# A two-layer graph network on one core: sources gathered from x and normalized on the edge, statistics corrected instead of read again

## What was changed

Block 0's gathers take the source rows of all 200 tiles first, from x itself, and then the destination rows of all tiles, from h. The logits loop of block 0 makes the layer norm of the gathered source rows on VectorE and ScalarE, keeps x + h of them as it goes along (so no row of `table_xt` is gathered any more), and forms for each chunk the row that `gat_base` would have given at the destinations, masked to the last edge of each node. `gat_base` counts statistics of its rows with one more product and one more VectorE operation for each 768 rows; `gat_values` of block 0 counts those of the rows that it scatters. `table_stats` is gone: the coefficients of block 1 come from the statistics of the base, less the masked rows of the base, plus those of the scattered rows. The transposes of `gat_base` go from four PSUM banks to two, those of the logits loop from two to one.

```diff
-                gather_edges(nc, block, held, m, w)
+                gather_edges(nc, block, held, a, m)
...
                 gather_sources(nc, block, held, m, w)
-                table_stats(nc, block, held, m, 1)
-                meet(nc, held, "stats1", block.tensor, block.scalar, block.vector)
                 norm_coefficients(nc, block, held, m, "gn1", m["AB"], a["gn_weight"][1:2, :], a["gn_bias"][1:2, :],
-                                  a["gn_mean_scale"][1:2, :], shift=a["gat_bias"][0:1, :])
+                                  a["gn_mean_scale"][1:2, :], shift=a["gat_bias"][0:1, :], marked=True)
...
@@ gat_base, TensorE and VectorE, each unit
+                pe.wait_ge(counted, USES * i + before(u, 2) + 1 + USES)
+                p, w = (C, TAIL) if tail else (P, W)
+                nc.tensor.matmul(upright_bank[u % 2][0:p, 0:w], m["wmean"][0:p, 0:p], HC[u % 4][0:p, 0:w],
+                                 start=True, stop=True).then_inc(upright, 1)
...
+                        nc.vector.bn_stats(m["stats"][:, bass.ds((2 * i + k) * NB + q, 1), :],
+                                           upright_bank[u % 2][:, 0:W]).then_inc(counted, 1)
...
@@ gather_edges
-            for t in range(c * CT, (c + 1) * CT):
-                for side in range(2):
...
-        pool.wait_ge(m["xt_ready"], 1)
-        more(pool)
...
+        for c in range(NCH + LEAD):
+            if c < NCH:
+                gather(c, 0, a["x"], rows_landed)
+            if c >= LEAD:
+                gather(c - LEAD, 1, m["T"][0], landed)
...
@@ gat_logits, TensorE
                     pe.wait_ge(landed[k], GATHERED * (i // 2 + 1))
-                    if i >= 2:
-                        pe.wait_ge(hidden, 2 * (i - 1))
+                    pe.wait_ge(joined, i + 1)
+                    if i:
+                        pe.wait_ge(hidden, 2 * i)
...
+            def found(i):
+                if i:
+                    pe.wait_ge(masked, i)
+                nc.tensor.matmul(base_bank[C:P, :], m["wrow"][C:P, :], chunk(i, slice(C, P)), start=True, stop=True).then_inc(based, 1)
...
             for i in range(NCH):
                 if i + 2 < NCH:
                     turn(i + 2)
                 if i + 1 < NCH:
                     project_self(i + 1)
+                    if not back:
+                        found(i + 1)
                 if i:
                     logits(i - 1)
                 project_edge(i)
...
@@ gat_logits, ScalarE
+            def square(i):
+                if 0 <= i < NCH:
...
+                    nc.scalar.activation(XR[i % SUMS][:, :, :], source_rows(i), ACT.Copy).then_inc(copied, 1)
+                    act.wait_ge(centred, i + 1)
...
+                    nc.scalar.activation(SE[i % 2][:, :, :], CE[i % NORM][:, :, :], ACT.Square).then_inc(squared, 1)
+
+            def root(i):
+                if 0 <= i < NCH:
+                    act.wait_ge(varied, 2 * i + 2)
+                    nc.scalar.activation(RE[i % NORM][:, 3, :], RE[i % NORM][:, 2, :], ACT.Sqrt).then_inc(rooted, 1)
...
             for i in range(NCH):
+                if not back:
+                    square(i + 5)
+                    root(i + 4)
                 if i + 2 < NCH:
                     prepare(i + 2)
...
@@ gat_logits, VectorE
+            def centre(i):
...
+                    nc.vector.tensor_reduce(r[:, 0, :], x, AX, ALU.add).then_inc(meaned, 1)
...
+                    nc.vector.tensor_scalar(r[:, 1, :], r[:, 0, :], -1.0 / C, None, ALU.mult).then_inc(meaned, 1)
...
+                    nc.vector.tensor_tensor(CE[i % NORM][:, :, :], x, r[:, 1, :].unsqueeze(2).to_broadcast([P, CT, C]),
+                                            ALU.add).then_inc(centred, 1)
...
+            def vary(i):
...
+                    nc.vector.tensor_reduce(r[:, 2, :], SE[i % 2][:, :, :], AX, ALU.add).then_inc(varied, 1)
...
+                    nc.vector.tensor_scalar(r[:, 2, :], r[:, 2, :], 1.0 / C, EPS, ALU.mult, ALU.add).then_inc(varied, 1)
...
+            def scale(i):
...
+                    nc.vector.reciprocal(r[:, 3, :], r[:, 3, :]).then_inc(inverted, 1)
...
+                    nc.vector.scalar_tensor_tensor(source_rows(i), CE[i % NORM][:, :, :], 0.0,
+                                                   r[:, 3, :].unsqueeze(2).to_broadcast([P, CT, C]), ALU.max, ALU.mult).then_inc(scaled, 1)
+                    dve.wait_ge(scaled, i + 1)
+                    nc.vector.tensor_tensor(x, x, source_rows(i), ALU.add).then_inc(joined, 1)
+
+            def norm(slot):
+                centre(slot + 5)
+                vary(slot + 4)
+                scale(slot + 3)
+
+            def mask(i):
+                dve.wait_ge(based, i + 1)
...
+                nc.vector.tensor_tensor(MB[i % 2][C:P, :], base_bank[C:P, :], CB[i % RING][C:P, :], ALU.mult).then_inc(masked, 1)
+                dve.wait_ge(masked, i + 1)
+                nc.vector.bn_stats(m["marked_stats"][C:P, 0, i, :], MB[i % 2][C:P, :]).then_inc(tallied, 1)
...
             for i in range(NCH):
+                if not back:
+                    norm(i)
                 if i + 2 < NCH:
                     differ(i + 2)
+                if not back:
+                    mask(i)
...
                 set_apart(i)
```

More of the change, by code:

```diff
@@ L44 @@
 WIN = E // NCH
-GATHERED = 16 * 2 * CT
+GATHERED = 16 * CT
 AHEAD = 16
@@ L48 @@
 ZCOLS = NSUB * SUB // 2 * P + TAIL
-EARLY, MORE = 18, 8
+LEAD = NCH
 NB = SUP // SUB
@@ L93, in build @@
         m["small"] = sb("small", [C, 16])
+        m["marked_stats"] = sb("marked_stats", [P, 2, NCH, 6])
+        m["marked_sums"] = sb("marked_sums", [P, 4])
         m["w1a"] = sb("w1a", [P, C])
@@ L595, in _, with norm_coefficients @@
                 two_by_two(pe, NSUP, turn, tail=True)
-def table_stats(nc, block, held, m, b):
-    stage = f"ts{b}"
-    table = m["T"][b]
+def norm_coefficients(nc, block, held, m, stage, AB, weight, bias, mean_scale, low=NSUB, rest=(NSUB, 1), shift=None, marked=False):
     with ExitStack() as ctx:
[L603 to L653, removed]
@@ L656, in norm_coefficients @@
[L656 to L661, removed]
+        moved, loaded, varied, rooted, made, spread, dv, gone_over, brought = sems(
+            held, nc, stage, "moved", "loaded", "varied", "rooted", "made", "spread", "dve_chain", "gone_over", "brought")
@@ L674, in _ @@
             act.dma_start(stats[0:C, groups - rest[1] - high:groups - rest[1], :], stats[C:P, 0:high, :]).then_inc(moved, 16)
+            if marked:
+                act.wait_ge(gone_over, 2)
+                act.dma_start(v[:, 9:13], m["marked_sums"][C:P, :]).then_inc(brought, 16)
             act.wait_ge(varied, 1)
@@ L683, in _ @@
             step = in_order(dve, dv)
+            if marked:
+                for n in range(2):
+                    nc.vector.bn_aggr(m["marked_sums"][C:P, 2 * n:2 * n + 2],
+                                      m["marked_stats"][C:P, n, :, :].rearrange("c n s -> c (n s)")).then_inc(gone_over, 1)
             dve.wait_ge(moved, 16)
@@ L687, in _ @@
             mean, var, w, b, scaled, t = (v[:, n:n + 1] for n in (0, 1, 2, 3, 5, 6))
+            if marked:
+                dve.wait_ge(brought, 16)
+                means, variances, both = v[:, 9:13:2], v[:, 10:13:2], v[:, 13:15]
+                part, before = float(EP) / N, v[:, 15:16]
+                step(nc.vector.tensor_tensor(before, mean, mean, ALU.mult))
+                step(nc.vector.tensor_tensor(var, var, before, ALU.add))
+                step(nc.vector.tensor_tensor(both, means, means, ALU.mult))
+                step(nc.vector.tensor_tensor(both, both, variances, ALU.add))
+                step(nc.vector.tensor_tensor(before, v[:, 14:15], v[:, 13:14], ALU.subtract))
+                step(nc.vector.scalar_tensor_tensor(var, before, part, var, ALU.mult, ALU.add))
+                step(nc.vector.tensor_tensor(before, v[:, 11:12], v[:, 9:10], ALU.subtract))
+                step(nc.vector.scalar_tensor_tensor(mean, before, part, mean, ALU.mult, ALU.add))
+                step(nc.vector.tensor_tensor(before, mean, mean, ALU.mult))
+                step(nc.vector.tensor_tensor(var, var, before, ALU.subtract))
             if shift is not None:
@@ L778, in gat_base @@
         fetched, kept = pair(held, nc, stage, "fetched"), pair(held, nc, stage, "kept")
-        turned, hidden, mixed, out, joined = sems(held, nc, stage, "turned", "hidden", "mixed", "out", "joined")
-        banks, AB = m["bank"], m["AB"]
+        turned, hidden, mixed, out, joined, upright, counted = sems(
+            held, nc, stage, "turned", "hidden", "mixed", "out", "joined", "upright", "counted")
+        AB = m["AB"]
+        turn_bank, upright_bank, row_bank = m["bank"][0:2], m["bank"][2:4], m["bank"][4:8]
         NB = SUP // SUB
@@ L807, in _ @@
                 sp.wait_ge(kept[k], 16 * (NSUP // 2 + 1))
-            sp.sem_inc(m["xt_ready"], 1)
         @block.tensor
         def _(pe):
-            pe.sem_inc(mixed, USES)
+            pe.sem_inc(upright, USES)
```

(171 more changed lines are left out.)

4 lines of the change are left out of this document (2 added, 2 removed).

## The program it belongs to

```python
h = relu(layernorm(x))                        # x: 50000 x 64, 25000 edges sorted by dst
r = h
for i in range(2):                            # GATv2, 4 heads, a self loop on every node
    g = relu(graph_norm(r, gn_weight[i], gn_bias[i], gn_mean_scale[i]))
    f = leaky_relu((g @ Wl)[src] + (g @ Wr)[dst] + ea @ We, 0.2)
    a = segment_softmax(f . att, dst)
    r = segment_sum((g @ Wl)[src] * a, dst).mean(heads) + bias
x = x + (r + h)
h = relu(layernorm(x))
edge = mlp(concat(h[src], edge_attr_64))      # batch norm over the edges
mean = segment_mean(edge, dst)
return x + mlp(concat(h, mean))               # batch norm over the nodes
```

## Where the time went without the edit

| what | before |
|---|---|
| time, median of 3 (us) | 2604.42 (2603.56 to 2608.63) |
| profiled execution: its own time, and its span (us) | 2602.82, 2600.8 |
| granted TensorE clock, mean | 0.806 |
| GpSimd, TensorE matmul, VectorE, ScalarE busy | 68%, 65%, 54%, 32% |
| first gathers (issue) | 133 to 666 us |
| `gat_base` | 203 to about 358 us |
| logits, block 0 | about 358 to 688 us |
| softmax, block 0, on VectorE | 700 to 747 us |
| values, block 0 | 773 to about 1043 us |
| `table_stats` | 1060 to 1122 us |
| coefficients, then logits, block 1 | 1122 to 1140, to 1418 us |
| softmax, block 1, on VectorE | 1430 to 1477 us |
| values, block 1, from | 1503 us |

### Its profile

One profiled execution on the slowest core, in us unless ns is written; L12 is line 12 of the kernel. 1 busy time (PEld: TensorE's weight loads), 2 busy tenths in 40 slices (PEclk: granted clock), 3 DMA queues, 4 the chain that ended last, 5 costly groups with the idle time before them and its releaser, 6 DMA issues. The chain is left out here.

```text
span 2600.8 us, 25789 instructions
## 1 busy us (share of the span) xinstructions
PE 1688.0 (65%) x6768; PEld 909.8 (35%) x6768; DVE 1411.5 (54%) x1931; ACT 840.9 (32%) x1330; POOL 1758.7 (68%) x1663
## 2 busy tenths in 40 slices
PE   2405669976419997359997079891666756664665
PEld 1305543322103333323332034340333435553455
DVE  8934334422246664355664545562677766662676
ACT  3402246643200000038886000000455533441343
POOL 7677777777756777577777747776777737777000
PEclk8657879988759998679999589995788876675888
DMA  5557963322425442533334266552565544521757
GB/s 209 198 100 298 332 222 86 90 75 55 78 66 167 151 153 84 168 100 96 96 96 125 62 181 200 176 163 91 177 219 193 170 120 145 178 92 43 312 213 266
DMA packets 204650, 393.20 MB, mean 151 GB/s; under 512 B 55568, under 2 KB 114968, under 8 KB 204400
## 3 DMA queue, kind: packets, MB, share of 16 engines
q1 hardware_dynamic: 126110, 268.18, 30.3%
q0 software_dynamic: 53104, 59.19, 10.0%
q10 hardware_dynamic: 25314, 64.43, 7.2%
HBM read 258.81 MB, written 138.60 MB: 153 GB/s over the span
## 5 line engine op out<-in xcount | busy, mean ns | idle before, releaser
L936 POOL DMA_INDIRECT edge_channels<-table_x,gidx x400 | 399.4, 999 | 141.6 <-issue 140.0
L1518 POOL DMA_INDIRECT table_mean<-en_out,sidx x200 | 228.0, 1140 | 95.4 <-issue 59.7
L1766 POOL DMA_INDIRECT en_changes<-table_dy,gidx x200 | 225.2, 1126 | 74.8 <-issue 61.2
L989 POOL DMA_INDIRECT gs_rows<-table_x,gidx x200 | 203.5, 1018 | 79.3 <-issue 57.0
L1518 POOL DMA_INDIRECT table_dy<-gv_out,sidx x200 | 196.5, 983 | 87.7 <-issue 61.8
L1518 POOL DMA_INDIRECT table_x<-gv_out,sidx x200 | 196.5, 983 | 85.0 <-issue 56.0
L956 POOL DMA_INDIRECT gx_rows<-table_xt,gidx x200 | 210.5, 1052 | 61.0 <-issue 61.0
L1088 PE MATMUL bank<-edge_channels,wself 128*128 128x512 f32 x400 | 211.9, 655 | 23.1 <-DVE gl_self L1204 17.2
L1394 PE MATMUL bank<-gv_weighted,wout 128*64 128x512 f32 x400 | 205.8, 639 | 27.6 <-DVE gv_weighted L1435 27.4
L1096 PE MATMUL bank<-gl_difference,wedge 80*128 80x512 f32 x400 | 198.2, 618 | 0.0
L1204 DVE SCALAR_TENSOR_TENSOR gl_self<-bank,gl_self 128x512 f32<-128x512 f32 x200 | 134.3, 690 | 115.5 <-PE bank L1096 113.6
(11 more groups left out here) (257 smaller groups left out, 3712.6 us busy)
## 6 DMA issues: line engine op xcount, KB each, us to landing
gv_alpha<-alpha_row SPq DMA_DIRECT2D x400, 128.0 KB
h_sum<-in_x SPq DMA_DIRECT2D x13, 960.0 KB, 4.9
table_x<-h_out ACTq DMA_DIRECT2D x13, 960.0 KB, 3.7
gb_sums<-in_x SPq DMA_DIRECT2D x13, 960.0 KB, 7.8
gb_rows<-table_x ACTq DMA_DIRECT2D x13, 960.0 KB
table_xt<-gb_sums SPq DMA_DIRECT2D x13, 960.0 KB
table_x<-gb_next ACTq DMA_DIRECT2D x13, 960.0 KB, 12.2
ts_rows<-table_x ACTq DMA_DIRECT2D x13, 960.0 KB, 5.2
```

Of the source, the lines that this page charges most:

```text
L936: pool.indirect_dma_start(m["HT"][:, at:at + C], None, m["T"][0][:, :], bass.IndirectOffsetOnAxis(ap=m["gidx"][:, t, side:side + 1], axis= ...
L989: pool.indirect_dma_start(m["G"][i % AHEAD][:, j, :], None, m["T"][1][:, :], bass.IndirectOffsetOnAxis(ap=m["gidx"][:, t, 0:1], axis=0)).t ...
L1518: pool.indirect_dma_start(table[:, :], bass.IndirectOffsetOnAxis(ap=m["sidx"][:, t:t + 1], axis=0), OE[k][:, j, :], None, bounds_check=N - ...
L1766: pool.indirect_dma_start(G[p % RING][:, j, :], None, m["DY"][:, :], bass.IndirectOffsetOnAxis(ap=m["gidx"][:, t, 0:1], axis=0)).then_inc( ...
```

## Expected

The first logits loop was to decide, paced by a ring through four engines at about 10.1 us a chunk: 232 us lost, 115 us gained, net +117 us, so 2720 us, range 2645 to 2775 us.

## Timing with the edit

Change in run time: +8.0%.

| what (us) | before | after |
|---|---|---|
| time, median of 4 runs each | 2605.43 (2603.56 to 2608.63) | 2811.94 (2809.83 to 2820.34) |
| span of the profiled execution | 2600.8 | 2818.7 |
| granted TensorE clock, mean | 0.806 | 0.781 |
| first loop, block 0: first difference | 364.1 | 431.3 |
| first loop, block 0: last selection starts | 687.3 | 1013.9 |

The ratio is 1.0797, with a 95% interval from 1.0772 to 1.0822: the change makes the kernel slower by 8%. The last four lines of the table say where. The first logits loop ends 327 us later (1013.9 - 687.3). Of that, 24 us come back before the values of block 0 start, and 91 us more up to the values of block 1: 212 us are left there. The spans differ by 218 us; the profiled execution after the change is the slowest of the four, and what makes the last 6 us stays open.

A forecast was written before the change was run, and what follows sets the result against it.

The forecast's parts named there:

- The ring: First logits loop: new work runs in turn through four engines, 1.8 + 1.8 + 1.5 + 0.6 + 3.8 = 9.5 us a chunk.
- the clock: First logits loop: a lower granted clock raises the 9.5 us a chunk to about 10.1 us.
- The start: First logits loop: first destination chunk lands near 407 us, after 200 gathers of 1.33 us from 133 us; fifty chunks from 412 us.
- The gains: About 22 us of waiting before block 0's values; in block 1 about 65 us of statistics and 28 us of waiting: 115 us.
- The dense stage's added products: Ahead of the first logits loop: the base's extra products hide before 412 us.
- The sum: Whole kernel: first loop ends 232 us later, 115 us are gained elsewhere, net +117 us, giving 2720 us.
- The other side: Ring doesn't close: VectorE's 6.5 us a chunk sets the pace, loop ends near 742 us, kernel about 2543 us; faster 0.14.

## Review

### Why the prediction was right in its direction and too low

**Main cause.** The change made the kernel 8% slower because in the first logits loop TensorE's queue has the product for the masked rows ahead of the logits and edge products. That product waits for VectorE's mask of the chunk before, which has to read the product's one PSUM bank before it is written again; the mask stands behind the difference, the difference behind ScalarE's rectifications, those behind the root, and the root behind VectorE's new centring, which itself waits for the edge products of the chunk before. The engines take turns instead of overlapping. This ring stretched a turn of the loop to 11.6 us, and the loop ended 327 us later than before. With that one product moved behind the edge products, and nothing else, a turn took 6.73 us and the kernel 2569.35 us instead of 2811.94 us.

**The ring was right.** The prediction foresaw this ring and added up its links to 9.5 us a turn at the full clock. When TensorE was kept busy in its wait by three products of no use, the granted clock was 1.00 and a turn took 9.54 us. That it fits so closely is partly luck: the masked rows' product took 1.0 us from its start to that of the logits products, and not 0.6 us, while centring and variance took about 1.6 us and not 1.8 us, and the root with the rectifications a little less than 1.8 us.

**The step that failed is the clock.** The prediction raised 9.5 us to "about 10.1 us" with a lower granted clock. Measured from the first chunk's second selection, the VectorE operation that ends a turn, to the last chunk's (446.6 to 1013.9 us, 49 turns) it was 11.6 us: the allowance of 0.6 us should have been about 2.1 us. The clock was granted at 0.69 on average over 500 us of the loop, with TensorE waiting up to 3.4 us in each turn before the masked rows' product. The Trainium skill, in "TensorE: Matmul & The Clock Gate", section "What's actually happening", gives the clock two levels, 1.2 and 2.4 GHz, and found none between. The trace agrees: the starts of a chunk's two selections, which follow the edge products, are 0.86 us apart in 14 of the 50 turns and 1.71 us in 35, and 0.69 is a mean. An allowance in tenths of a microsecond, spread over the whole turn, misses this: the links behind the pause, TensorE's products and the second selection, were 4.77 us at the full clock and 8.23 us in a turn whose selections are 1.71 us apart. Filling the pause gave back 106 us of the time.

**The start was 19 us late.** It was forecast at 412 us, and the loop's first operation on destination rows came at 431 us. The 200 source gathers took 1.45 us each (132.9 to 422.4 us), not the 1.33 us of the forecast. That was a mean from 240 to 740 us, most of it behind the dense stage ahead of the loop: the first 200 gathers of the kernel before took 1.38 us each (132.9 to 409.4 us). The rest is the change's: between 132.5 and 423 us GpSimd waits 21.1 us for earlier rows to land, against 1.6 us in the kernel before. In the code a gather waits for the gathers of its own side two chunks back, which are four now and were eight; that this is the reason was not tested by itself. That the late start costs something was right: with destination rows only eight chunks behind their sources the loop began at 368 us and the kernel took 2748.33 us, 64 us less; with that and the moved product together it took 2513.37 us.

**The gains were right.** Forecast were 22 us of waiting before the values of block 0, and 93 us in block 1 (65 us of the table's statistics and 28 us of waiting before the values), together 115 us; measured, between the loop's end and the values of block 0 and from there to the values of block 1, were 24 and 91 us. In block 1, 62 us are saved between the last weighting of block 0 and the first difference of block 1, and 26 us between softmax and values. The dense stage's added products hide, as was forecast: VectorE's first operation of the loop comes at 364.8 us, 3.7 us later than before (361.1 us), and the loop waits for destination rows until 431 us anyway.

**The sum.** Forecast: 232 us lost, 115 us won. Measured: 327 us lost, 115 us won up to the values of block 1. The missing 95 us are 19 us of start and about 75 us of pace (1.5 us in 50 turns). The time of 2811.94 us lies above the range's end of 2775 us; the range left no room for the clock at its lower level in most turns.

**The other side.** Had the ring not closed, VectorE's own work of about 6.5 us a turn was to set the pace, and the kernel was to take about 2543 us. With the ring opened a turn took 6.73 us and the kernel 2569.35 us, 26 us more; its loop began at 427.5 us, 15 us behind the forecast's 412 us. The price was near, but it was not added up from links, and it is not VectorE's work alone: VectorE is busy 5.67 us of such a turn, and waits 0.7 us of it for ScalarE.

### What to carry to other kernels

An in-order queue makes every instruction behind a wait wait as well. Put a product that waits for another engine's newest step, be it for an operand or, as here, for its only PSUM bank to be read, behind the products that are ready, and look for rings by following one chunk's waits through all engines back to where they began. The Trainium skill states the in-order part in "TensorE: Matmul & The Clock Gate", section "The mechanism" (products start and end in program order); here the logits products, whose operands were ready at 652.30 us, started at 658.82 us behind the one that waited. When a change puts a pause into each turn of a TensorE loop, price TensorE's links behind the pause at the lower clock level too (here 8.23 us instead of 4.77 us), and let that price set the top of the range. When a ring is opened, ask what sets the pace next: here it was the added work on VectorE and ScalarE, at 6.73 us a turn, and not the gathers.

### What the runs showed that was not expected

The prediction foresaw neither of these. Adding 144 useless products made the kernel 106 us faster (2811.9 to 2706.3 us): TensorE's pause before the masked rows' product fell from 2.3 us on average (3.4 us at most) to about 0.8 us, and the granted clock in the loop rose from 0.69 to 1.00. In the changed kernel single turns differ by a third with the same instructions: the second selections at 604.88, 614.44 and 627.50 us are 9.56 and 13.06 us apart; the first is about the turn of the filled kernel, at its full clock.
